# A fused attention and feed-forward layer: Gelu of the first batch in one ScalarE pass, attention moved 15 steps back, lower weight pieces on VectorE, accumulators dealt out anew

## What was changed

The first 16 steps take Gelu from ScalarE in one pass, and VectorE only multiplies it by up; later steps keep the chain of five. Heads start at step 20 instead of 5 and are spread evenly to step 247, which gives 28 steps with two heads instead of 10. GpSimd's lower weight pieces move to VectorE; VectorE's clearing of v_pad moves to GpSimd. Gate and up get three PSUM banks instead of two, and the tokens' transposes, latents, queries, keys and values share one bank (m) instead of two, each waiting until its last content has been split. The projections of batch 0 move from ahead of step 0 into steps 6 to 15, and the loads of the packed weights come ahead of those of the attention weights. Tokens, chain, inter and ffn get a buffer more.

```diff
...
-LAG, LATE = 5, 3
-TWICE = (17, 21, 25, 29, 33, 241, 243, 245, 247, 249)
 SLOTS = STEPS * B + 6
 
-
-def starts():
-
-    return [n for n in range(LAG, STEPS * B) for _ in range(1 + (n in TWICE))][:STEPS * B]
-
-
-START = starts()
+LAG, END = 20, 247
+START = [round(LAG + h * (END - LAG) / (STEPS * B - 1)) for h in range(STEPS * B)]
+
+
+LATENT = [START[STEPS * b] - 14 for b in range(B)]
+QUERIES, KEYS, VALUES = 2, 5, 7
+
+
+def token_slots():
+
+    slots = [-1, 1, 15]
+    for b in range(3, B):
+        first = max(STEPS * (b - 2) + 2, slots[-1] + 2)
+        slots.append(min(l + VALUES + 4 for l in LATENT if l + VALUES + 4 >= first))
+    return slots
+
+
+TOKENS = token_slots()
...
+        xT_hi = sb("xT_hi", [P, 3, KT, S], F16)
+        xT_lo = sb("xT_lo", [P, 3, KT, S], F16)
...
-        chain = sb("chain", [P, 2, S])
-        inter = sb("inter", [P, 2, S])
+        chain = sb("chain", [P, 3, S])
+        inter = sb("inter", [P, 3, S])
...
-        ffn = sb("ffn", [P, TT * D])
+        ffn = sb("ffn", [P, 3, TT * D])
...
-        gu = [bank("gu0"), bank("gu1")]
+        gu = [bank("gu0"), bank("gu1"), bank("gu2")]
         acc = bank("acc")
         sc_ps = bank("sc_ps")
         r_ps = bank("r_ps")
         o_ps = bank("o_ps")
-        m0 = bank("m0")
-        m1 = bank("m1")
+        m = bank("m")
...
             load_tokens(0)
+            load_chunk(0)
+            load_tokens(1)
+            load_chunk(1)
+            load_chunk(2)
             sp.dma_start(aw[:, A_WKV:A_WK].rearrange("p (t c n) -> p t c n", t=KT, c=2),
                          wkv.rearrange("(p t c) n -> p t c n", t=KT, c=1).to_broadcast([P, KT, 2, L])).then_inc(aw_loaded[0], 16)
             sp.dma_start(aw[:, A_WQ:A_WKV].rearrange("p (t n) -> p t n", t=KT),
                          wq.rearrange("(p t) n -> p t n", t=KT)).then_inc(aw_loaded[0], 16)
             for c0, w in ((A_WK, wk), (A_WV, wv)):
                 sp.dma_start(aw[:, c0:c0 + D], w.rearrange("(c l) n -> c l n", c=1).to_broadcast([2, L, D])).then_inc(aw_loaded[1], 16)
-            load_chunk(1)
-            load_tokens(1)
-            load_chunk(2)
             load_chunk(3)
-            store_queries(0)
-            store_keys(0)
-            load_queries(0)
-            load_keys(0)
             load_chunk(4)
...
-            def weights_lo(c):
-                pool.wait_ge(w_hi_done, c + 1)
-                nc.gpsimd.tensor_tensor(w_lo[:, c].rearrange("p a m n -> p (a m n)"),
-                                        wf[:, c % 2].rearrange("p a n -> p (a n)"),
-                                        w_hi[:, c].rearrange("p a m n -> p (a m n)"), ALU.subtract).then_inc(w_ready, 1)
...
+            def gelus(n):
+                act.wait_ge(gu_done, n + 1)
+                nc.scalar.activation(chain[:, n % 3, :], gu[n % 3][:, 0:S], ACT.Gelu_apprx_tanh, scale=MLP_DOWN).then_inc(gelu_first, 1)
...
+                if n < STEPS:
+                    gelus(n)
+                elif n < STEPS * B:
                     squares(n)
                 for h in heads[:1]:
...
+                if STEPS <= n < STEPS * B:
                     tanhs(n)
...
+                if n % 2 == 1 and n // 2 + 2 < CHUNKS:
+                    weights_hi(n // 2 + 2)
+                if n == 4:
+                    weights_of_attention(0, 2, 0, A_WK)
+                if n == 5:
+                    weights_of_attention(1, 2, A_WK, A_WO)
...
+            def weights_lo(c):
+                dve.wait_ge(w_hi_done, c + 1)
+                nc.vector.tensor_tensor(w_lo[:, c].rearrange("p a m n -> p (a m n)"),
+                                        wf[:, c % 2].rearrange("p a n -> p (a n)"),
+                                        w_hi[:, c].rearrange("p a m n -> p (a m n)"), ALU.subtract).then_inc(w_ready, 1)
...
             def gated(n):
 
-                if n > 1:
-                    dve.wait_ge(i_split, n - 1)
-                dve.wait_ge(gelu_done, n + 1)
-                nc.vector.scalar_tensor_tensor(out=inter[:, n % 2, :], in0=chain[:, n % 2, :], scalar=0.5 * MLP_DOWN * MLP_DOWN,
-                                               in1=gu[n % 2][:, S:2 * S], op0=ALU.mult, op1=ALU.mult).then_inc(inter_done, 1)
+                if n > 2:
+                    dve.wait_ge(i_split, n - 2)
+                if n < STEPS:
+                    dve.wait_ge(gelu_first, n + 1)
+                    scale = MLP_DOWN
+                else:
+                    dve.wait_ge(gelu_done, n - STEPS + 1)
+                    scale = 0.5 * MLP_DOWN * MLP_DOWN
+                nc.vector.scalar_tensor_tensor(out=inter[:, n % 3, :], in0=chain[:, n % 3, :], scalar=scale,
+                                               in1=gu[n % 3][:, S:2 * S], op0=ALU.mult, op1=ALU.mult).then_inc(inter_done, 1)
...
+                c = n // 2 + 2
+                if c < CHUNKS:
+                    if n % 2 == 0:
+                        shifted(c)
+                        valued(c)
+                    else:
+                        scaled(c)
                 for h in heads[:1]:
                     maximum(h, 0)
-                if 0 < n <= STEPS * B:
+                if STEPS < n <= STEPS * B:
...
+                if n % 2 == 0 and c <= CHUNKS:
+                    weights_lo(c - 1)
                 if n == 5:
-                    values_lo(0)
-                if n == STEPS - 1:
+                    weights_of_attention(0, 0, A_WK)
+                if n == 6:
+                    weights_of_attention(1, A_WK, A_WO)
+                if n == 25:
                     weights_of_attention(2, A_WO, A_END)
...
-                if n < STEPS * B:
+                if STEPS <= n < STEPS * B:
                     polynomial(n)
...
-            nc.vector.memset(v_pad[:, :, :, :, :, :].rearrange("p c a t h d -> p (c a t h d)").bitcast(F32), 0.0).then_inc(padded, 1)
             stats(0)
             moments(0)
             shifted(0)
             valued(0)
-            weights_of_attention(0, 0, A_WK)
             scaled(0)
             tokens_lo(0)
+            stats(1)
+            moments(1)
+            weights_lo(0)
             shifted(1)
             valued(1)
-            latent_lo(0)
-            weights_of_attention(1, A_WK, A_WO)
-            queries_lo(0)
             scaled(1)
-            keys_lo(0)
             dve.wait_ge(const_ready, 4)
...
+            def m_free(n):
+
+                for done, uses in ((x_split, used(TOKENS, n)), (lat_split, used(LATENT, n)), (q_split, used(LATENT, n - QUERIES)),
+                                   (k_split, used(LATENT, n - KEYS)), (v_split, 2 * used(LATENT, n - VALUES))):
+                    if uses > 0:
+                        pe.wait_ge(done, uses)
...
-                if n > 1:
-                    pe.wait_ge(inter_done, n - 1)
+                if n > 2:
+                    pe.wait_ge(inter_done, n - 2)
...
-                if n == 2:
-                    values(0)
-                if b + 1 < B:
-                    if i == 1 + late:
-                        transpose_tokens(b + 1)
-                    if i == 3 + late:
-                        latent(b + 1)
-                    if i in (5 + late, 6 + late):
-                        queries(b + 1, i - 5 - late)
-                    if i == 7 + late:
-                        keys(b + 1)
-                    if i == 13:
-                        values(b + 1)
+                for b in range(B):
+                    if b > 0 and n == TOKENS[b]:
+                        transpose_tokens(b)
+                    if n == LATENT[b]:
+                        latent(b)
+                    if n in (LATENT[b] + QUERIES, LATENT[b] + QUERIES + 1):
+                        queries(b, n - LATENT[b] - QUERIES)
+                    if n == LATENT[b] + KEYS:
+                        keys(b)
+                    if n == LATENT[b] + VALUES:
+                        values(b)
...
             transpose_tokens(0)
-            pe.wait_ge(aw_ready, 1)
-            latent(0)
-            queries(0, 0)
-            queries(0, 1)
-            pe.wait_ge(aw_ready, 2)
-            keys(0)
             for n in range(SLOTS):
...
```

More of the change, by code:

```diff
@@ L89, in last_head, with used @@
     return START[STEPS * b + STEPS - 1]
+def used(slots, n):
+    return sum(s < n for s in slots)
 def layer(nc, x, wq, wkv, wk, wv, wo, packed, scales, out):
@@ L216, in load_tokens @@
             def load_tokens(b):
-                if b > 0:
-                    sp.wait_ge(xn_ready, TT * b)
-                sp.dma_start(x_in[:, :, :], x_tok[b]).then_inc(x_loaded, 16)
+                if b > 1:
+                    sp.wait_ge(xn_ready, TT * (b - 1))
+                sp.dma_start(x_in[:, b % 2, :, :], x_tok[b]).then_inc(x_loaded[b % 2], 16)
             def load_chunk(c):
@@ L280, in slot @@
                         transpose_pair(h // 2)
[L281 to L289, removed]
-                if b + 1 < B:
[L291 to L301, removed]
+                if n in (2, 4, 6):
```

(190 more changed lines are left out.)

83 lines of the change are left out of this document (31 added, 52 removed).

## The program it belongs to

```python
def dequant_nvfp4(W_packed, scales, block=32):
    low, high = W_packed & 15, W_packed >> 4 & 15
    idx = jnp.stack([low, high], axis=-1).reshape(N, -1)
    vals = NVFP4_LUT[idx].reshape(N, K // block, block) * scales[:, :, None]
    return vals.reshape(N, K)

x = L0_attn_x                                   # [16, 256, 256]
xn = _layernorm(x, axis=-1)
# attention
q = (xn @ Wq).reshape(B, S, H, hd); kv_latent = xn @ Wkv
k, v = kv_latent @ Wk, kv_latent @ Wv           # 16 heads of 16
mask = (ki <= qi) & ((qi - ki < 128) | (ki < 16))
attn = softmax(where(mask, q k^T * hd ** -0.5, min))
att = (attn @ v) @ Wo
# feed-forward, 2048 units
gate, up = xn @ Wg.T, xn @ Wu.T
gelu = tanh(0.7978845608028654 * (gate + 0.044715 * gate ** 3)) * gate * 0.5 + gate * 0.5
ffn = (gelu * up) @ Wd.T
return x + att + ffn
```

## The kernel as it stood

| what | value |
|---|---|
| median of three runs | 770.1 us |
| the profiled execution's own time | 771.75 us |
| its span in the profile | 769.9 us |
| TensorE matmul busy (7,392 matmuls) | 706.3 us, 92% |
| VectorE busy | 642.1 us, 83% |
| ScalarE busy | 608.3 us, 79% |
| GpSimd busy | 487.6 us, 63% |
| mean granted TensorE clock | 0.978 |

### Its profile

How to read it: one execution, slowest core, us unless ns; L and a number is a source line. 1 busy time by engine, 2 the same in 40 slices (tenths; PEclk the granted TensorE clock), 3 DMA queues, 4 the chain that set the end, 5 groups by cost and what they waited for, 6 DMA issues and landing times.

```text
span 769.9 us, 21614 instructions
## 1 busy us (share of the span) xinstructions
PE 706.3 (92%) x7392; PEld 588.4 (76%) x7392; DVE 642.1 (83%) x2325; ACT 608.3 (79%) x1952; POOL 487.6 (63%) x612
## 2 busy tenths in 40 slices
PE   2476789899999999999999999999999999999877
PEld 1354567788888888888888888888888878888666
DVE  4898787888888888888888888888888888888876
ACT  5256788787888888888888888888888888888882
POOL 3188776665667666666667666666667666666663
PEclk9678899999999999999999999999999999999999
DMA  6741485659576776859676775868676685858543
GB/s 180 209 151 22 106 175 128 142 112 193 104 170 127 126 156 101 183 111 192 106 170 126 133 150 95 188 111 192 104 176 121 129 149 102 187 97 193 97 76 69
DMA packets 247537, 105.07 MB, mean 136 GB/s; under 512 B 203780, under 2 KB 241156, under 8 KB 247428
## 3 DMA queue, kind: packets, MB, share of 16 engines
q1 hardware_dynamic: 247148, 102.92, 65.1%
q10 hardware_dynamic: 280, 0.79, 0.4%
HBM read 32.37 MB, written 20.97 MB: 69 GB/s over the span
## 4 chain that ended last, share of the span: by engine, by line
DVE 42%; ACT 24%; issue 15%; PE 7%; DMA 5%; POOL 4%; SPq 2%; DVEq 0%; ACTq 0%; POOLq 0%
DVE chain L729 11%; ACT chain L509 11%; DVE chain L723 10%; ACT probs L491 8%; DVE inter L737 6%; DVE i_hi L744 4%; DMA pT<-p_pieces 4%; PE gu L833 3%; ACT chain L504 3%; DVE nmax L716 2%; DVE probs L716 2%; PE acc L833 2%; POOL i_lo L356 2%; DMA sc<-scales 1%; DVE moved L591 1%
## 5 line engine op out<-in xcount | busy, mean ns | idle before, releaser
L356 POOL TENSOR_TENSOR i_lo<-inter,i_hi 128x256 f16<-128x256 f32 x256 | 178.6, 698 | 243.5 <-DVE i_hi L744 224.5
L833 PE MATMUL gu<-xT_hi,w_hi 128*128 128x256 f16 x1024 | 282.9, 276 | 13.8 <-POOL w_lo L333 7.8
L491 ACT ACTIVATE probs<-probs,nmax 128x128 f32<-128x128 f32 (+1 forms) x512 | 229.5, 448 | 73.6 <-DVE nmax L716 73.2
L833 PE MATMUL gu<-xT_lo,w_hi 128*128 128x256 f16 x1024 | 282.6, 276 | 0.0
L833 PE MATMUL gu<-xT_hi,w_lo 128*128 128x256 f16 x1024 | 282.5, 276 | 0.0
L363 POOL TENSOR_TENSOR p_pieces<-probs,p_pieces 128x384 f16<-128x384 f32 x256 | 237.1, 926 | 10.7 <-ACT p_pieces L430 10.7
L716 DVE CUSTOM_DVE_ANT_0 probs<-sc_ps,mask 128x128 f32<-128x128 f32 (+1 forms) x512 | 178.6, 350 | 10.4 <-PE sc_ps L833 6.7
L729 DVE SCALAR_TENSOR_TENSOR chain<-chain,gu 128x256 f32<-128x256 f32 x256 | 107.6, 421 | 59.6 <-ACT chain L509 58.1
L833 PE MATMUL acc<-w_hi,i_hi 128*128 128x256 f16 x512 | 141.3, 276 | 9.8 <-POOL i_lo L356 9.0
L509 ACT ACTIVATE chain<-chain 128x256 f32<-128x256 f32 x256 | 106.5, 416 | 44.9 <-DVE chain L723 36.5
L833 PE MATMUL acc<-w_lo,i_hi 128*128 128x256 f16 x512 | 140.7, 275 | 0.0
(11 more groups left out here) (79 smaller groups left out, 909.7 us busy)
## 6 DMA issues: line engine op xcount, KB each, us to landing
q_rows<-q_pieces SPq DMA_DIRECT2D x16, 512.0 KB, 3.5
k_rows<-k_pieces SPq DMA_DIRECT2D x32, 256.0 KB, 3.5
q_stack<-q_rows SPq DMA_DIRECT2D x16, 512.0 KB, 5.2
k_stack<-k_rows SPq DMA_DIRECT2D x32, 256.0 KB, 5.6
x_in<-x SPq DMA_DIRECT2D x16, 256.0 KB, 3.4
x_res<-x SPq DMA_DIRECT2D x16, 256.0 KB, 3.2
out<-o_sb SPq DMA_DIRECT2D x15, 256.0 KB, 3.6
pk<-packed SPq DMA_DIRECT2D x7, 384.0 KB
```

The lines of the kernel that those rows point to most:

```text
L356: nc.gpsimd.tensor_tensor(i_lo[:, n % 4, :], inter[:, n % 2, :], i_hi[:, n % 4, :], ALU.subtract).then_inc(i_split, 1)
L491: op = nc.scalar.activation(probs[:, h % 4, c0:c1], probs[:, h % 4, c0:c1], ACT.Exp, bias=nmax[:, h % 2, t:t + 1], scale=-1.0, accum_out=r ...
L833: op = nc.tensor.matmul(out_, w, m, start=begin and j == 0, stop=end and j == len(terms) - 1, skip_group_check=loose)
```

## Timing with the edit

The kernel now needs 1.0% more time.

The changed kernel takes 777.9 us (776.1 to 781.0, four runs) against 770.2 us in the same session: 1.0105 times as long, 95% interval 1.0071 to 1.0138. It is slower by about 8 us. The profiled execution took 781.0 us, with a span of 779.2 us.

A forecast was written before the change was run, and what follows sets the result against it. The prediction took TensorE to bound the middle, with the change acting on the ends of that stretch. It summed 770 - 22 (start) + 8 (doubled steps) - 1 (end) = 755 us, 8 in 10 between 745 and 767.

The forecast's parts named there:

- where the time lies: TensorE bounds 200 to 700 us; the first 120 us lose 65 us, VectorE's sum stays level, step 20 comes at 86 us.
- the price of the lower pieces on VectorE: In the first 120 us, eight lower weight pieces moved to VectorE cost 1.7 us each, 14 us more.
- the gain of the start: Up to step 20, at 86 us, TensorE loses 43 us instead of 65, a gain of 22 us.
- the price of the doubled steps: Eighteen more steps with two heads, 0.7 us each waiting for the only score bank: up to 13 us, taken as 8.
- way to slower: Decoding delays step 20 to 102 us, doubled steps cost 1 us each, the mixed accumulator stalls: 774 us; slower 0.07.
- the end gives back 1 us: The end of the kernel, less crowded with heads, gives back about 1 us.

## Afterwards

### Why the prediction was wrong

The prediction was 755 us, faster; the kernel went to 777.9 us, slower by 8 us.

**The main cause.** The start was won and more than lost again in the middle. By starting attention at step 20 and ending it at step 247, the change puts two heads into 28 steps. From step 40 to step 240, which hold 25 of these doubled steps, it loses 44 us against the kernel before: 15.8 us in TensorE's busy time, as 25 more heads come there, and 28.2 us in TensorE standing (32.8 instead of 4.6 us). Of the 32.8 us, 31.3 us are 38 waits for VectorE to clear the single score bank, all but two of them in a doubled step or at the start of the next. With no doubled step at all, and everything else kept, the same 200 steps took 554.0 instead of 585.7 us and held no such wait: so the doubled steps, with their additional heads, cost 31.7 of the 44 us. With a second score bank in place of the third gate bank the kernel took 767.4 us, against 779.7 us with two gate banks and one score bank.

**Right: where the time lies.** The prediction said that TensorE bounds the middle, that the first 120 us lose some 65 us to decoding, that VectorE's sum stays level there, and that step 20 would come at 86 us. VectorE was busy 94.50 us of the first 120 instead of 93.80, and ScalarE read the gates of step 20 at 89.0 us, 24 us earlier than before.

**Right: the price of the lower pieces on VectorE.** It was put at 1.7 us a chunk and measured 1.75 us.

**Too large: the gain of the start.** The prediction took 43 us as lost by step 20, instead of 65 us by 120 us, and so 22 us as gained. By 89.0 us TensorE had done 420 matmuls, 39 us of work at the prediction's own 10.7 a microsecond where it had 43, and the step came 3 us later: 50 us were lost, and 15 us gained. The steps say the same. At step 40 the lead was 27.9 us; from there on the change had 15.8 us more busy time until step 240 and 3.0 us less after it, 12.8 us in all, so 15 us of the lead were net.

**Wrong: the price of the doubled steps.** This is the step that failed, by 20 us; the gain of the start was off by 7 us. The prediction took 0.7 us a wait and one wait a doubled step, counted 18 more such steps as at most 13 us, and cut that to 8 us because they are evenly spread. The waits measured 0.82 us each, near what was assumed, but there were 38 of them in the stretch, for 25 doubled steps: 1.5 a step, 1.25 us a step in all. A doubled step stops TensorE before its own second head and again before the next step's head, since the second head's maxima come behind the polynomial in VectorE's order. The trace before had this price already: from 120 to 200 us and from 700 to 750 us it shows 14 waits and 10.0 us, and these stretches hold eight of its ten doubled steps (three and five), so 1.75 waits and 1.25 us a step. The prediction took the number of waits for the number of steps. At 1.25 us the 18 additional steps come to 22.5 us, and even spreading saved nothing: a spread step cost the same 1.25 us as one of the crowded ones before. None of the ten old doubled steps lies between steps 40 and 240, so TensorE stands 28.2 us longer there, where the prediction had 8. Over the whole run the waits for the score bank rose from 16.6 to 35.7 us, 19 us, since most of those of the old ten go from the start and the end; that relief is part of the two other terms here.

The prediction named this price in its way to slower, at 1 us a doubled step, but only together with a step 20 at 102 us and with stalls at the one bank that the projections share. Neither of these came: step 20 was at 89.0 us, and no wait of TensorE for that bank shows between steps 40 and 240.

**Wrong: that the end gives back 1 us.** From step 240 on the change is 6.8 us shorter, of which 3.0 us is less work, so it gave 3.8 us. The sum, in the profiled spans: 27.9 won by step 40, 44.0 lost by step 240, 6.8 won at the end, 9.3 us slower. In the prediction's terms it won 15 us instead of 22, lost 28 instead of 8 and won 4 instead of 1.

**What the score bank alone explains, and what it doesn't.** A second score bank in place of the third gate bank takes away 29.3 us of waits in these 200 steps, and 13.9 us come back as waits for the products, their lower pieces and the emptying of their accumulator. The 200 steps are 9.6 us shorter, the whole kernel 12.3 us. Of the 13.9 us, 10.7 us come in the three steps after a doubled one, so a doubled step also overloads the chain behind the gates, and the bank was only the first place where it showed. That kernel has two gate banks; all eight banks are dealt out, and whether a third gate bank beside the second score bank would hide some of these waits was not tried. The Trainium skill, in "Perfetto Trace Analysis", section "Matmuls", says that independent groups of matmuls should rotate through PSUM banks so that emptying one overlaps the next; the trace agrees as far as the waits for the bank go (29.3 us to none), and shows that it need not give the whole of them back.

**Still open.** Without any doubled step the 200 steps still took 554.0 us against 541.7 us in the kernel before, with as many heads: TensorE stands 6.9 us longer (11.5 instead of 4.6) and is busy 5.4 us longer, with nearly as many matmuls (5,788 and 5,792). Of the standing, 8.2 us are waits for the lower pieces of the products, none for the bank that the projections share. They come in the first and the fourth step of every batch (0.42 and 0.23 us), each behind a step in which VectorE has two operations of the whole batch; the change itself brought the pair ahead of the longer wait together. Whether moving them apart would remove the waits was not tried, and what makes the busy time longer is not known.

### What to carry to other kernels

Work that is moved out of the start has to be paid where the bounding engine is already full, so price the place where it lands as carefully as the place that it leaves. When a schedule doubles work in one step, count the waits on every buffer of which there is one, in the step and in the next one, in the order in which each engine's list has them. And when a spare bank is to be given out, look for the buffer that TensorE waits for in the full stretch: here the third gate bank was worth 1 to 2 us, within the scatter, and the same bank for the scores 12 us.

### What the runs showed of the hardware

VectorE's unpacking and GpSimd's lower pieces got in each other's way in the kernel before. From the timelines of GpSimd and of VectorE of that kernel (start us, us):

```profile
28.12 3.09 POOL L333 TENSOR_TENSOR w_lo<-wf,w_hi 128x1536 f16<-128x1536 f32 x1 [9.87 <-ACT w_hi L430]
```

```profile
28.16 3.86 DVE L600 TENSOR_SCALAR value<-moved 128x1536 uint16<-128x1536 uint16 x1
...
37.65 0.96 DVE L600 TENSOR_SCALAR value<-moved 128x1536 uint16<-128x1536 uint16 x1
```

The same operation took 3.86 us beside GpSimd's and 0.96 us without it: it started 0.04 us after GpSimd's and ended 0.8 us after it. The Trainium skill, in "SBUF — State Buffer", section "Who interferes with whom", says that an operation of VectorE such as this one can run in a mode that takes a pair of ports shared with GpSimd, and that whichever of the two issues first keeps the pair for its whole instruction while the other is blocked; the trace agrees. This is part of why the unpacking became shorter with the move to VectorE. Of the eight such operations before, one stood beside a lower weight piece; three more took 1.24 to 1.48 us beside GpSimd's lower pieces of the products and of the probabilities, and the heads' later start took the latter out of this stretch too.

The granted clock can fall in the middle after TensorE has stood. In the changed kernel it was 0.50 (1.2 GHz) from 338.1 to 341.5 us, just after two waits for the score bank, of 1.04 and 0.84 us; there 21 matmuls were run, and 52 in the next 3.4 us at a granted clock of 0.99. It fell once more, from 505.4 to 508.8 us. The kernel before has no such drop between 120 and 700 us, and neither has the kernel with two gate banks and one score bank between steps 40 and 240, though TensorE stands 31.0 us there.

Heads alone are not cheap: after the last step of the kernel without doubled steps, four heads took 6.7 us. Its chain shows 3.66 us of that in the transposing transfer of the probabilities, with no gates left to run beside it: TensorE was busy 24.44 of the last 52.20 us.
